# An autocorrelation stage pipelined one batch deeper, part of its VectorE work on ScalarE, and the last up product of a sparse MLP stored before it is used

**Trace summary.** The page is one execution under the profiler, slowest core; times in us unless marked ns, Lnnn a source line. Parts: engine busy times, 40 slices in busy tenths (PEclk is TensorE's granted clock), DMA queues, the critical chain, the costliest instruction groups (busy, mean ns, idle before and its releaser), DMA issues. The chain is left out here.

```text
span 4404.4 us, 61337 instructions
## 1 busy us (share of the span) xinstructions
PE 4056.5 (92%) x19554; PEld 2324.7 (53%) x19554; DVE 2880.4 (65%) x6332; ACT 1806.2 (41%) x3555; POOL 813.1 (18%) x633
## 2 busy tenths in 40 slices
PE   8999999799997999899689999999999797899899
PEld 4455554566664555466355556565656353444454
DVE  4555454666665544348888888888898824888432
ACT  3343333355553111036665555556565602333100
POOL 0000000211112455510102130202121121100344
PEclk9999999899998999999789999999999898999999
DMA  3001010232223243488477989898989686444221
GB/s 143 29 29 43 29 35 28 103 109 99 101 96 136 106 160 160 194 296 273 164 272 239 325 286 327 273 321 291 315 292 303 240 276 210 134 140 143 88 96 67
DMA packets 206200, 767.61 MB, mean 174 GB/s; under 512 B 22785, under 2 KB 40578, under 8 KB 203906
## 3 DMA queue, kind: packets, MB, share of 16 engines
q1 hardware_dynamic: 205954, 764.45, 50.7%
HBM read 654.79 MB, written 84.41 MB: 168 GB/s over the span
## 5 line engine op out<-in xcount | busy, mean ns | idle before, releaser
L2464 PE MATMUL g_ps<-g_ring,g_xT 128*128 128x344 f32 x3584 | 1065.5, 459 | 91.1 <-ACT g_u L2353 38.0
L2464 PEld LDWEIGHTS g_ps<-g_ring,g_xT 128*128 128x128 f32 x3584 | 687.2, 193 | 460.8 <-ACT g_u L2353 39.1
L2543 PE MATMUL g_ps<-g_ring,g_sT 128*128 128x512 f32 (+1 forms) x1232 | 533.7, 593 | 3.5 <-ACTq L2379 1.9
L2365 ACT ACTIVATE g_spare_act<-g_high,g_small 128x1504 bf16<-128x1504 uint16 x256 | 394.5, 1542 | 310.5 <-DVE g_small L2123 186.4
L2365 ACT ACTIVATE g_spare_act<-g_low,g_small 128x1504 bf16<-128x1504 uint16 x256 | 394.4, 1543 | 167.9 <-DVE g_small L2123 154.0
L2543 PEld LDWEIGHTS g_ps<-g_ring,g_sT 128*128 128x128 f32 (+1 forms) x1232 | 232.2, 190 | 292.7 <-issue 290.5
L2096 DVE TENSOR_SCALAR_CACHE_REDUCE g_spare<-g_low,g_small 128x1248 uint16<-128x1248 uint16 x256 | 376.5, 1508 | 8.5 <-issue 4.8
L2096 DVE TENSOR_SCALAR_CACHE_REDUCE g_spare<-g_high,g_small 128x1248 uint16<-128x1248 uint16 x256 | 376.3, 1507 | 2.0 <-issue 0.5
L624 PE MATMUL a_ps<-a_wqkv,a_xT 128*128 128x512 f32 x768 | 337.8, 593 | 0.0
L560 ACT ACTIVATE a_probs<-a_ps,a_nmax 128x128 f32<-128x128 f32 x512 | 181.3, 366 | 215.4 <-DVE a_nmax L469 207.3
L2155 DVE TENSOR_TENSOR g_u<-g_u,g_ps 128x344 f32<-128x344 f32 x276 | 138.4, 510 | 161.9 <-PE g_ps L2464 131.8
(11 more groups left out here) (298 smaller groups left out, 6024.9 us busy)
## 6 DMA issues: line engine op xcount, KB each, us to landing
g_ring<-w_sums SPq DMA_DIRECT2D x256, 688.0 KB, 5.0
g_ring<-in_w_gu SPq DMA_DIRECT2D x192, 688.0 KB, 5.2
g_ring<-w_down_sums SPq DMA_DIRECT2D x160, 512.0 KB, 4.6
g_ring<-in_w_down SPq DMA_DIRECT2D x120, 512.0 KB, 4.5
x<-k_xr SPq DMA_DIRECT2D x80, 512.0 KB, 2.9
k_xn<-x SPq DMA_DIRECT2D x80, 512.0 KB, 5.5
k_xr<-x SPq DMA_DIRECT2D x64, 512.0 KB, 6.1
m_blocks<-in_w_gu SPq DMA_DIRECT2D x16, 1376.0 KB, 9.3
```

The lines of the kernel that those rows point to most:

```text
L2365: nc.scalar.activation(spare_act[:, p, :], keys[:, p, DVE_COLS:I], ACT.Sign, scale=-1.0, bias=trial[:, p:p + 1], accum_out=signs[:, p:p + 1])
L2464: last = nc.tensor.matmul(PS[:, bank, 0:WIDE], xT[:, half, a, c, :], ring[:, slot, c * WIDE:(c + 1) * WIDE], start=(c == 0), stop=(c == HC ...
L2543: last = nc.tensor.matmul(PS[:, DOWN_BANK[k], :], sT[0:q, DOWN_PRODUCTS[k][0], c + h, :], ring[0:q, slot, h * BANK:(h + 1) * BANK], start= ...
```

**Starting point.**

| stretch of the span (us) | what runs | PE busy | DVE busy | ACT busy | PEclk |
|---|---|---|---|---|---|
| 3300 to 3500 | MLP, late pairs | 197.18 | 166.32 | 120.75 | 1.00 |
| 3500 to 3700 | last MLP pair, start of the autocorrelation | 149.60 | 67.29 | 41.47 | 0.86 |
| 3800 to 3900 | autocorrelation | 90.27 | 86.67 | 37.70 | 1.00 |
| 3900 to 4000 | autocorrelation | 90.25 | 87.09 | 37.56 | 1.00 |

**Task.**

```python
def sparse_mlp(x, w_gate, w_up, w_down):           # I = 2752
    s = silu(einsum('bsh,ih->bsi', x, w_gate))
    idx = top_k(-abs(s), int(0.5 * I))             # the smaller half of each row is set to 0
    s = s with s[row, idx] = 0
    s = s * einsum('bsh,ih->bsi', x, w_up)
    return einsum('bsi,hi->bsh', s, w_down)

def autocorrelation(Q, K, V):                      # Q = layernorm(x), K = V = ctx; 8 heads, L = 128
    corr = ifft(fft(q) * conj(fft(k))).real        # over the 128 positions
    w, idx = top_k(corr, 9)                        # 9 lags for each channel
    w = softmax(w)
    out = sum_i w[i] * v[min(idx[i] + pos, L - 1)]
    return out
```

**Patch.** In the MLP, the last pair's up product no longer goes through the small buffers into a product with s at each step. Its outputs are stored whole in `first_up`, which lies in sT and which the first pair uses in the same way; nine of the 32 counts of the last pair's search, the threshold and the masking move from the time ahead of the up product into it, and the product with s and eight groups of transposes follow it.

In the autocorrelation, keys and queries are transformed two batches ahead and values one batch ahead. The search for the largest lags of the next batch stands around the products of this batch. The even value spectrum is no longer transformed: the key spectrum serves for it (the query matrix now holds the padded sum, and the mean is left out of the lags, which shifts all lags of a channel alike). The layer norm's statistics are two passes of ScalarE with accumulation and some one-column operations on GpSimd, where they were batch norm statistics on VectorE. The weights are multiplied by their inverse sum on ScalarE, in eight calls, each releasing one transpose. The load of the next x tile stays the first DMA of a step; the swap of the values is the last.

```diff
 
                 def body(j, half, left):
                     first, second = is_first(j), isinstance(j, int) and j == 1
-                    done = 0 if first else COUNTS_BEHIND_FIRST if second else COUNTS_EARLY if left else COUNTS
+                    done = 0 if first else COUNTS_BEHIND_FIRST if second else COUNTS_EARLY
                     counts = iter(range(done, COUNTS))
...
-                    elif left:
+                    else:
...
+                        if left:
+                            some(1)
                         v.wait_ge(y_added, 4 * j)
+                        if not left:
+                            v.wait_ge(down_read, READS * j)
                         for q in range(STEPS):
-                            gate_step(j + 1, 1 - half, q, next_late)
+                            if left:
+                                gate_step(j + 1, 1 - half, q, next_late)
+                            else:
+                                whole_up_step(j, q, next_late)
                         for _ in range(COUNTS):
                             next_late(None)
                     if first or second:
                         for p in range(2):
                             sizes(half, p)
                             keep(half, p)
-                    if first:
-                        for p in range(2):
-                            part = s[:, 2 * half + p, :]
-                            nc.vector.tensor_tensor(part, part, first_up[:, p, 0:I], ALU.mult)
-                        v.drain().then_inc(h_ready, 4 * STEPS)
-                    counts = iter(range(COUNTS_BEHIND_FIRST if first else COUNTS_EARLY if left == 2 else COUNTS if left else 0))
+                    if first or not left:
+                        for q in range(STEPS):
+                            for p in range(2):
+                                n = slice(2 * q * WIDE, 2 * (q + 1) * WIDE)
+                                part = s[:, 2 * half + p, n]
+                                nc.vector.tensor_tensor(part, part, first_up[:, p, n], ALU.mult)
+                            v.drain().then_inc(h_ready, 4)
+
+                    counts = iter(range(COUNTS_BEHIND_FIRST if first else COUNTS_EARLY if left else 0))
 
                     def some_next(n):
                         for _, at in zip(range(n), counts):
 
                     if left:
                         begin(j + 1, 1 - half)
-                    if not first:
+                    if left and not first:
                         for q in range(STEPS):
                             weighed(j, q)
-                            if not left and q == 0:
-                                threshold()
-                                sizes(half, 0)
-                                keep(half, 0)
-                                sizes(half, 1)
-                                v.wait_ge(y_added, 4 * j)
-                                up_step(j, q, lambda at: keep(half, 1) if at == 0 else None)
-                            else:
-                                up_step(j, q, lambda at: some_next(1))
+                            up_step(j, q, lambda at: some_next(1))
                     some_next(1)
                     if left == 2:
...
                     if left:
                         gate(j + 1, 1 - half)
                     up(j, half, left)
-                    if is_first(j):
+                    if is_first(j) or not left:
                         for n in range(EARLY):
-                            turn_h(j, half, n)
+                            turn_h(j, half, n, True)
                     pe.wait_ge(sT_ready, len(TURNS) * j + EARLY)
                     for i, (k, c, n) in enumerate(DOWN):
...
 TOPLAGS = 9
 
 
-KF, VE, VO, WE, WO, INV, INVS, INV_E, INV_ES, INV_O, INV_OS = range(11)
+QF, KF, VO, WE, WO, INV, INVS, INV_E, INV_ES, INV_O, INV_OS = range(11)
 MATRICES = 11
...
         wT = sb("wT", [P, D])
         best = sb("best", [P, DC, 8])
...
                 def step(b, it, p, last):
                     if not last:
                         norm.load_one(sp, it + 1, p)
+                        load_kv(it + 1, p)
                     sp.wait_ge(x_tile[p].free, x_tile[p].turn(it))
                     sp.dma_start(xr[:, p, :], rows(x_in, it, p)).then_inc(x_tile[p].full, 16)
                     if p == 1:
                         store(it, 0)
                     elif not is_first(b):
                         store(it - 1, 1)
+                    if not last:
+                        cross_keys(b + 2, p)
                     if not (last and p == 1):
-                        cross_keys(b + 1)
-                    for i in range(2):
-                        sp.wait_ge(vf_ready[i], b + 1)
-                        cross(vf[:, 2 * i, :], vf[:, 2 * i + 1, :], vf_crossed[i])
-                    if not last:
-                        load_kv(it + 1, p)
+                        cross_values(b + 1)
 
                 each_batch(sp, step)
...
                 def powers(it):
+
                     for p in range(2):
-                        pool.wait_ge(norm.var_ready[p], it + 1)
-                        if not (isinstance(it, int) and it == 0):
-                            pool.wait_ge(norm.ready[p], it)
-                        norm_power(nc, norm.st[:, p, :], norm.nhalf[:, :])
+                        st = norm.st[:, p, :]
+                        pool.wait_ge(sum_ready[p], it)
+                        nc.gpsimd.tensor_tensor(st[:, 1:2], st[:, 0:1], share[:, 0:1], ALU.mult).then_inc(mean_ready[p], 1)
+                        pool.wait_ge(square_ready[p], it)
+                        nc.gpsimd.tensor_tensor(st[:, 2:3], st[:, 2:3], share[:, 1:2], ALU.mult)
                         pool.drain()
-                        pool.tensor_scalar(shift[:, p:p + 1], norm.st[:, p, 12:13], norm.st[:, p, 15:16], -1.0,
-                                           ALU.mult, ALU.mult).then_inc(shift_ready[p], 1)
-
-                powers(0)
+                        pool.tensor_scalar(st[:, 14:15], st[:, 2:3], EPS, None, ALU.add)
+                        pool.drain()
+                        norm_power(nc, st, norm.nhalf[:, :])
+                        pool.drain()
+                        pool.tensor_scalar(shift[:, p:p + 1], st[:, 1:2], st[:, 15:16], None, ALU.mult
+                                           ).then_inc(shift_ready[p], 1)
+
...
-                                            ).then_inc(w_ready, 1)
-
-                def weighted(b, it, p, last):
-
-                    if not is_first(b):
-                        v.wait_ge(wprod_read, b)
-                    for i in range(2):
-                        v.wait_ge(vf_crossed[i], 32 * (b + 1))
-                        for j, (bank, turn) in enumerate(at(f"w{i}", it, p, last)):
-                            t = slice(j * BANK, (j + 1) * BANK)
-                            v.wait_ge(full[bank], turn)
-                            nc.vector.tensor_tensor(wprod[:, 2 * i, t], PS[:, bank, :], vf[:, 2 * i, t], ALU.mult)
-                            nc.vector.tensor_tensor(wprod[:, 2 * i + 1, t], PS[:, bank, :], vf[:, 2 * i + 1, t], ALU.mult
-                                                    ).then_inc(free[bank], 1)
-                    v.drain().then_inc(wprod_ready, 1)
-
-                product(0, None, 0, False)
+                    nc.vector.reciprocal(wsum[:, :], wsum[:, :]).then_inc(inverse_ready, 1)
+
+                def weighted(b, i, spectra, it, p, last):
+
+                    for j, (bank, turn) in enumerate(at(f"w{i}", it, p, last)):
+                        t = slice(j * BANK, (j + 1) * BANK)
+                        v.wait_ge(full[bank], turn)
+                        nc.vector.tensor_tensor(wprod[:, 2 * i, t], PS[:, bank, :], spectra[:, 0, t], ALU.mult)
+                        nc.vector.tensor_tensor(wprod[:, 2 * i + 1, t], PS[:, bank, :], spectra[:, 1, t], ALU.mult
+                                                ).then_inc(free[bank], 1)
+
+                for p in range(2):
+                    product(p, 0, p, banks.of(f"q{p}"))
+                top_first(0, 0)
+                top_rest(0, 0)
 
                 def step(b, it, p, last):
-                    top_first(b, p)
                     if p == 1:
                         add(b - 1, it, 0, last)
                     elif not is_first(b):
                         add(b - 1, it - 1, 1, False)
-                    top_rest(b, p)
                     if not (last and p == 1):
-                        product(b + 1, it, p, last)
+                        top_first(b + 1, 1 - p)
+                    if not is_first(b):
+                        v.wait_ge(wprod_read, b)
+                    weighted(b, 0, kf[:, p, :, :], it, p, last)
+                    v.drain().then_inc(kf_read, 1)
+                    v.wait_ge(vf_crossed, 32 * (b + 1))
+                    weighted(b, 1, vf[:, :, :], it, p, last)
+                    v.drain().then_inc(wprod_ready, 1)
```

(124 more changed lines are left out.)

98 lines of the change are left out of this document (56 added, 42 removed).

**Forecast.** TensorE and VectorE bound the old autocorrelation, a ScalarE loop the new; the MLP's gain of 27 us and the autocorrelation's loss of about 23 nearly cancel, giving 4410 us, 8 in 10 between 4372 and 4438.

**After the run.** New time over old: 1.0101, so slower.

The changed kernel took 4449.27 us, the median of five executions (4448.54 to 4459.27), beside 4408.64 us for the kernel before (4406.54 to 4423.16). The ratio is 1.0101, with a 95% interval of 1.0083 to 1.0119: about 41 us slower, and slower than the whole range of the prediction. The profiled execution has a span of 4447.0 us.

The account below looks back on a forecast made before the run.

Parts of the forecast that it names:

- Where the time is set: Autocorrelation: TensorE and VectorE bound the old step together; a serial loop through ScalarE, its x load behind the values' swap, binds the new.
- The length of the loop: Autocorrelation, new step: the serial loop through ScalarE sums to 28 us, above the 25 of now.
- Load and landing: Autocorrelation loop: ScalarE waits 1.2 us for the issues and 5.2 us for the x tile's landing.
- statistics and norm: Autocorrelation loop: two statistics passes and normalisation at 1.24 us each, about 2.7 us of GpSimd steps; put at 6.6 us.
- lags, scalings and transposed weights: Autocorrelation loop: lags 1.1, eight scalings 2.45 and transposed weights 1.4 make 5 us.
- The term that was mis-sized: Autocorrelation loop, TensorE: weight transforms 3.7, keys and queries 3.7, values 1.85, with the last evacuation, make 10 us.
- The length of the old step: Autocorrelation before the change: six batches take 150 us, 25 each.
- The fill: Start of the autocorrelation: with the last batch's shorter remainder it changes the time by a few us more.
- The last steps: Autocorrelation: the last two steps have no statistics and win about 7 us each.
- The MLP: Last pair's up product to down product: 77 us instead of 104.2, as the stored product fills idle time; gain 27.
- strongest way to "faster": Autocorrelation: x load or GpSimd steps fast enough to close the loop in 25 us or less; about 4380 us; faster 0.40.
- What VectorE was spared: Autocorrelation: VectorE loses some 3 us of work per batch.

**Why the prediction was wrong.**

The change made the kernel 41 us slower, for two reasons in its autocorrelation. The deeper pipeline closed a serial loop of 29.6 us a step through ScalarE, where a step had taken 25.8: 45.7 us over twelve steps. And the first steps waited for loads that were queued behind the next stage's weights: 22.1 us, once. The MLP's part won 23.6 us against them. With the MLP's part alone the kernel took 4380 us, 30 less than the kernel before on the same chip; so the autocorrelation's part costs some 69 us (4449 - 4380). Of these, 37 went away when only the x loads were issued a step earlier (4412 us), 24 of them in the twelve steps and 13 in the fill. Filling TensorE's wait with useless products, and leaving the loads where they were, brought back 28 (4421 us). With both, and the first load of keys and values moved ahead of the last stage's weights, all of it went away within the intervals (4383.5 us). Measured each beside its own executions of the kernel before, whose median moved between 4409 and 4412 us, the differences are +41 for the change, 0 with the x loads earlier, +10 with the products, -27 with all repairs and -30 for the MLP's part alone.

- **Where the time is set.** The prediction said that TensorE and VectorE bound the old step and that a loop through ScalarE would bind the new one, because the x tile is loaded only behind the values' swap. For the new step that held: the trace shows ScalarE waiting 5.9 to 6.4 us for the load in each of the twelve steps. In the old step TensorE waited at most 0.85 us at a time (3890 to 3941 us); that VectorE bound it too, with 87 us busy in 100, no run shows. The Trainium skill, page "DMA: Bandwidth & Descriptors", section "Anatomy of one DMA — SWDGE (gpsimd) path", says that DMA engines do not wait on semaphores and that a wait happens in the issuing sequencer. The trace agrees: the load was issued 1.16 us after the second swap (3926.94 to 3928.10). A SyncE that waits for one tile holds back every load that stands later in its program: with the x loads placed ahead of the swaps the wait for them went.
- **The length of the loop.** It said 28 us; 29.6 were measured. Load and landing were 6.2 (forecast 6.4), statistics and norm 5.9 (forecast 6.6, though its own terms, three passes of 1.24 and 2.7, add up to 6.4), lags, scalings and transposed weights 4.8 (5). The term that was mis-sized is TensorE's, 10 in the forecast and nearly 13 here: weight transforms of 3.7 us, taken from rows at full clock, took 5.1 to 6.7, or 6.1 (30.7 / 5) in the mean of the five steps from 3900 to 4050 us. The granted clock was 0.61 in one of them that took 6.09, after TensorE had waited 2.87 us and then transposed at the pace of ScalarE's scalings. With the wait filled the clock was 1.00, the transforms 3.70 and the step 27.3 us. The Trainium skill, page "TensorE: Matmul & The Clock Gate", section "HAM oscillation — how this bites in real kernels", describes a loop whose short bursts of matmuls are separated by waits and which pays for the low clock again in each iteration. The trace shows the same recurrence, with the transforms at 5.1 to 6.7 us in all but the last two steps, behind waits of 2.2 to 3.1 us from the second step on.
- **The length of the old step.** It said 25 us, from six batches in 150 us. Cut at the same event, the transposes, it was 25.8 in the mean of twelve. So the old step was put 0.8 us too short and the new one 1.6: the loss was 3.8 us a step and not 3.
- **The fill.** It was not worked out, and with the shorter remainder of the last batch it was put at about 5 us won (42 lost, 14 won in the last two steps, 23 in all). The fill lost 22.1 us: 83.1 instead of 61.0 us from the first key transform to the transposes of batch 1. One batch deeper means that the first step already needs the x tile and the keys of the next pair, and both are queued behind the weights of the last stage. ScalarE waited 22.47 us for that x tile. With the first x load alone moved ahead of them 12 us came back; with the keys' load too, the later x loads a step earlier and the wait filled, 20 (62.9 us). This step failed outright, and it is the largest single miss.
- **The last steps.** They were to win about 7 us each. From the transposes of batch 14 to those of batch 15 a step did win 6.2 us (24.4 to 18.2). The one ahead of it lost 2.8 (25.4 to 28.2): its wait for the scalings had shrunk to 1.29 us, but it still held transforms of 6.12 us at the low clock, and keys, queries and values besides. From the transposes of batch 15 to the next stage it was 1.7 longer (25.8 to 27.5). In all the stretch from batch 13 to the next stage won 1.7.
- **The MLP.** It said 77 us instead of 104, a gain of 27. The trace has 80.6, a gain of 23.6, and with this part alone the median fell by 30 us, with an interval of 19 to 36. The mechanism was right; what follows the matrix work was sized at 12 us and took 15.6 (80.6 - 65.0).

The prediction's strongest way to "faster" was a loop that closes in 25 us. No run here closed it below 25.6: with the loads off the path a chain through TensorE (transform back, lags, their evacuation, scalings, transposes, transforms, next keys and values) took 27.3 us, and 25.6 at full clock, which is what a step in the middle took before.

In sum, the traces differ by 42.6 us where the forecast was 4 less than before. The MLP missed 3.4 (23.6 gained for 27). The twelve steps missed 9.7 (45.7 lost for 36). The fill and the steps behind the twelve missed 33: they lost 20.4 us (22.1 - 1.7), where the forecast had 13 won (6 lost in two more steps, 14 won in the last two, 5 won in fill and remainder).

That the statistics moved to ScalarE is not the cause: with them back on VectorE at the start of the step the kernel took 4461 us, since they began behind the same tile and the rest of VectorE's search. What VectorE was spared is real, as forecast some 3 us a step (87.09 us busy in 100 at 25.6 us a step are 22.3; 65.23 at 29.6 are 19.3), and bought nothing, as VectorE no longer set the step.

What stays open: how much a deeper pipeline could win with another order on ScalarE, for instance the scalings ahead of the evacuation of the lags. It was not tried.

**What to carry to other kernels.**

Before pipelining deeper, follow each engine's program once around the loop, SyncE's too: a load that needs nothing but a free buffer belongs ahead of every wait for this step's results, or its latency joins the loop. Prologue transfers of a later stage have to be looked at again, since a deeper pipeline needs its second inputs earlier. A wait of two or three microseconds on TensorE costs more than itself when the clock falls behind it (here another 2.3 us a step), so the transforms behind it are to be sized at the lower clock too.

**What the runs showed of the hardware.**

The granted clock fell after short pauses. In the changed kernel, with 2.87 us of waiting, the transforms behind it ran at 0.61. With the x loads issued a step earlier, 1.26 us of waiting and transposes that ran at the pace of another engine (2.38 us for work of 1.1), they ran at 0.69. With the wait of the changed kernel filled by 2.8 us of products they ran at 1.00, although the transposes were still partly paced (1.9 us). It isn't a matter of the pause alone: in the changed kernel the transposes of batch 14 follow a wait of 1.29 us, and the transforms behind them took 3.70. With the loads moved and the wait filled in all steps but the last two, the same wait of 1.29 us and the same transposes (2.29 us) stood ahead of transforms of batch 14 that took 6.70, at 0.55. And in the kernel before, the transforms of batch 2 took 5.39 behind a wait of 1.71 us, where with the MLP's part alone they took 3.69 behind 1.70. What decides it was not settled. The transposes and transforms of batch 14 in the changed kernel:

```profile
4116.02 2.28 PE L2965 MATMUL c_ps<-k_ident,c_left 128*128 128x128 f32 x8 [1.29 <-ACT c_left L2877]
4119.03 3.70 PE L2925 MATMUL c_ps<-c_wT,c_mats 128*128 128x512 f32 x8 [0.72 <-ACTq L2906]
```

A statistics pass of ScalarE over 128 x 1024 took 1.06 us (sum) or 1.15 us (squares), and 0.19 us more to read the accumulator; the plain pass of the norm took 1.24.
